# Moving constants, low weight parts and a residual stage into the turns of two attention stages, with plain transposes and earlier filler products

### What does this kernel compute?

```python
sx = jnp.einsum('bsh,ndh->bnsd', x, hl_w) + hl_b[None, :, None, :]
...
resid = sx[jnp.arange(nh), jnp.arange(nh)]
hn = layernorm(mixed + resid, ln_g, ln_b)
```

### Which lines change?

- The low parts of the split weights are made by GpSimd in the expert stage's turns 33 and 34; the tokenizer makes the first part only. Their two buffers live longer for it.
- The constants of the expert stage are written by GpSimd in ALiBi's turns 3, 4, 5, 33 and 35, those of the Taylor stage in the expert stage's turns 35, 36 and 37. Their tiles are allocated ahead of all stages.
- The block of residual rows is gone. Its statistics, scales, normalised rows, transposes and products stand in ALiBi's turns 32 to 36; the normalising itself is on ScalarE.
- Four turnings that were float32 products with the identity (ALiBi's x, the expert stage's x and z, the mixture's gate) are transpose instructions, with an increment of a semaphore on TensorE ahead of each pair.
- The two bursts of 16 products in ALiBi's turns 4 and 5 are gone; its turns 1 and 2 hold 21 such products each.

```diff
@@ tokenizer, gpsimd
             nc.gpsimd.tensor_copy(w_parts[:, 0], whole[:]).then_inc(parts_set, 1)
-            pool.wait_ge(parts_set, 2)
-            nc.gpsimd.tensor_tensor(rest[:], whole[:], w_parts[:, 0], ALU.subtract).then_inc(parts_set, 1)
-            pool.wait_ge(parts_set, 3)
-            nc.gpsimd.tensor_copy(w_parts[:, 1], rest[:]).then_inc(parts_set, 1)
-            nc.gpsimd.tensor_copy(w_parts[:, 2], w_parts[:, 0]).then_inc(parts_set, 1)
-            pool.wait_ge(parts_set, 5)
-            nc.gpsimd.tensor_tensor(w_parts[0:C, 2], rest[0:C], w_parts[0:C, 1], ALU.subtract).then_inc(parts_set, 1)
@@ alibi_attention, gpsimd, body(t, par)
+                if isinstance(t, int) and t == 3:
+                    expert_queries()
+                if isinstance(t, int) and t == 4:
+                    expert_keys()
+                if isinstance(t, int) and t == 5:
+                    expert_masks()
                 if valid(t - 1):
                     spread_keys(t - 1, odd)
                 if valid(t - 3):
                     causal(t - 3, 1)
+                if isinstance(t, int) and t == B:
+                    residual_rstds()
+                if isinstance(t, int) and t == B + 1:
+                    expert_values()
+                if isinstance(t, int) and t == B + 3:
+                    expert_zeros()
@@ alibi_attention, tensor
-                if isinstance(u, int) and u in WARM_AT:
-                    for _ in range(WARM):
-                        nc.tensor.matmul(R[:], w_parts[:, 0, 0:128], w_parts[:, 0, 128:640], start=True, stop=True)
...
+                pe.sem_inc(sem["settled"], 1)
                 for h in range(HALVES):
-                    last = nc.tensor.matmul(X[:, 1, h * P:(h + 1) * P], xn[:, h].rearrange("p a c -> p (a c)"),
-                                            ident[0:P, 0:P], start=True, stop=True)
+                    last = nc.tensor.transpose(X[:, 1, h * P:(h + 1) * P], xn[:, h].rearrange("p a c -> p (a c)"),
+                                               ident[0:P, 0:P])
...
+            def keep_busy(n):
+
+                for _ in range(n):
+                    nc.tensor.matmul(O[:], w_parts[:, 0, 0:128], w_parts[:, 0, 128:640], start=True, stop=True)
...
+                filling = isinstance(t, int) and t in (1, 2)
+                if isinstance(t, int) and t == 1:
+                    keep_busy(12)
                 if isinstance(t, int) and t == 2:
+                    keep_busy(12)
                     pe.wait_ge(sem["consts"], CONSTS)
                     pe.wait_ge(sem["cleared"], CLEARED)
...
                 if valid(t - 1):
                     transposed_x(t, t - 1)
+                if filling:
+                    keep_busy(3)
...
                     project_v(t, par)
+                if filling:
+                    keep_busy(3)
...
                     project_qk("wk", odd)
+                if filling:
+                    keep_busy(3)
...
+                if isinstance(t, int) and t == B + 3:
+                    residual_transposed()
+                if isinstance(t, int) and t == B + 4:
+                    residual_projected()
+
+            def residual_transposed():
+                pe.wait_ge(sem["xn_ready"], B + 1)
+                pe.wait_ge(sem["r_used"], 4 * B)
+                pe.wait_ge(sem["q_used"], 2 * B)
+                pe.sem_inc(sem["settled"], 1)
+                for i in range(ROWS):
+                    dst = R[0:C, i * P:(i + 1) * P] if i < 4 else X[0:C, 1, (i - 4) * P:(i - 3) * P]
+                    last = nc.tensor.transpose(dst, res_xn[:, i, :], ident[0:P, 0:P])
+                last.then_inc(sem["r_full"], 1)
+
+            def residual_projected():
+                pe.wait_ge(sem["xT_used"], B + 2)
+                pe.wait_ge(sem["t_used"], 2 * U * B)
+                for i in range(ROWS):
+                    last = nc.tensor.matmul(T[0:P, 1, i * D:(i + 1) * D], res_xT[:, i, :],
+                                            w("hl", C)[:, (i // HALVES) * D:(i // HALVES + 1) * D], start=True, stop=True)
+                last.then_inc(sem["r_full"], 1)
@@ expert_attention
-    residual_rows(env, residual)
...
@@ expert_attention, gpsimd, body(t, par)
+                if isinstance(t, int) and t == B + 1:
+                    weight_parts_low()
+                if isinstance(t, int) and t == B + 2:
+                    weight_parts_last()
+                if isinstance(t, int) and t == B + 3:
+                    taylor_masks()
+                if isinstance(t, int) and t == B + 4:
+                    taylor_temperatures()
+                if isinstance(t, int) and t == B + 5:
+                    taylor_fills()
@@ expert_attention, tensor
+            def turn(t, name, rows, src):
+
+                before = use_before(t, name)
+                if before:
+                    pe.wait_ge(sem[before[0]], before[1])
+                pe.sem_inc(sem["settled"], 1)
+                for h in range(HALVES):
+                    last = nc.tensor.transpose(X[0:rows, h * P:(h + 1) * P], src(h), ident[0:P, 0:P])
                 last.then_inc(sem[name + "_full"], 1)
...
-                        fill(t, "xT", by_halves(C, P, lambda h: xn[:, h, :], lambda h: ident[0:P, 0:P]))
+                        turn(t, "xT", C, lambda h: xn[:, h, :])
@@ expert_attention and taylor_attention, tensor, scalar, vector
-            pe.wait_ge(sem["consts"], CONSTS)
@@ mixture, tensor
+                    pe.sem_inc(fence, 1)
                     for h in range(HALVES):
-                        last = nc.tensor.matmul(GT[0:E, h * P:(h + 1) * P], gate[p][:, h, :], ident[0:P, 0:P],
-                                                start=True, stop=True)
+                        last = nc.tensor.transpose(GT[0:E, h * P:(h + 1) * P], gate[p][:, h, :], ident[0:P, 0:P])
                     last.then_inc(gateT_full, 1)
```

More of the change, by code:

```diff
@@ L45 @@
 TS = float(TD) ** 0.25
-TS2, TS4 = TS * TS, TS ** 4
+DIST = TD // 2 + 1
+F = DIST * TD
+HC = 128 // F
+CHUNKS = [(a, min(HC, TH - a)) for a in range(0, TH, HC)]
+V1 = TD + 1
 WEIGHTS = {}
@@ L93, in build @@
         env = dict(nc=nc, stream=stream, w=w, ident=ident, identb=identb, ones=ones,
-                   neg_half=neg_half, residual=residual, w_parts=w_parts)
+                   neg_half=neg_half, residual=residual, w_parts=w_parts, whole=whole, rest=rest,
+                   expert=expert_tiles(nc, ctx), taylor=taylor_tiles(nc, ctx))
         tokenizer(env, x_t, tok_w, weights, wsb)
@@ L99, in build, with expert_tiles, sb, two @@
         mixture(env, out)
+def expert_tiles(nc, ctx):
+    def sb(name, shape, dt=F32):
+        return ctx.enter_context(nc.sbuf_tensor("ex_" + name, shape, dt))
+    def two(name, shape, dt=F32):
+        return [sb(f"{name}{i}", shape, dt) for i in range(2)]
+    return dict(
+        one_row=sb("one_row", [128, 1]), eye=sb("eye", [128, 128], BF16), maskA=sb("maskA", [128, 128], BF16),
+        maskB=sb("maskB", [128, 64], BF16), ewkb=sb("ewkb", [128, NH, 128], BF16), ewqb=sb("ewqb", [128, NE * 128], BF16),
+        vals=two("vals", [128, 2, NH, 32]), negmaxA=two("negmaxA", [128, 128], BF16),
+        negmaxB=two("negmaxB", [128, 160], BF16), zn=two("zn", [P, HALVES, 2, C]), sxT=two("sxT", [128, 192]),
+        kT=two("kT", [128, 192]), qTb=two("qTb", [128, NE, 192], BF16), z=sb("z", [P, HALVES, 2, C]),
+        h1m=sb("h1m", [C + 1, N]), glog=sb("glog", [P, HALVES, NE + 1, NH, NE]))
+def taylor_tiles(nc, ctx):
+    def sb(name, shape, dt=F32):
+        return ctx.enter_context(nc.sbuf_tensor("ta_" + name, shape, dt))
+    def two(name, shape, dt=F32):
+        return [sb(f"{name}{i}", shape, dt) for i in range(2)]
+    return dict(
+        qkn=two("qkn", [P, HALVES, 2 * C + 1]), mask2=sb("mask2", [HC * F, HC, V1]), twice=sb("twice", [HC * F, HC, V1]),
+        mask1=sb("mask1", [C + 1, TH, V1]), mask_kv2=sb("mask_kv2", [HC * F, TH, V1]), temp2=sb("temp2", [HC * F, TH]),
+        v1=two("v1_", [P, HALVES, TH, V1]), least=sb("least", [P, HALVES, 16]),
+        kk=two("kk", [P, HALVES, len(CHUNKS) * HC, DIST, TD]), qT=two("qT", [C + 1, N]), xT=two("xT", [C + 1, N]),
+        yT=two("yT", [C + 1, N]))
 def clear_semaphores(nc, sems):
@@ L404, in alibi_attention @@
     nc, stream, w = env["nc"], env["stream"], env["w"]
-    ident, neg_half, w_parts = env["ident"], env["neg_half"], env["w_parts"]
+    ident, neg_half, w_parts, residual = env["ident"], env["neg_half"], env["w_parts"], env["residual"]
     U = HEADS // QUAD
@@ L490, in _ @@
         def _(pool):
+            ex = env["expert"]
             count = [0]
@@ L527, in constants, with expert_queries @@
                 assert count[0] == CONSTS, count
+            def expert_queries():
+                const(nc.gpsimd.tensor_copy(ex["ewqb"][:], w("ewq")))
+                const(nc.gpsimd.memset(ex["one_row"][:], 0.0))
+                for n in range(NH):
```

(119 more changed lines are left out.)

177 lines of the change are left out of this document (36 added, 141 removed).

### What does the profiler show before the change?

How to read it: one execution, slowest core, us unless ns; L and a number is a source line. 1 busy time by engine, 2 the same in 40 slices (tenths; PEclk the granted TensorE clock), 3 DMA queues, 4 the chain that set the end, 5 groups by cost and what they waited for, 6 DMA issues and landing times. The chain is left out here.

```text
span 1539.9 us, 47398 instructions
## 1 busy us (share of the span) xinstructions
PE 1359.4 (88%) x16310; PEld 979.1 (64%) x16310; DVE 1048.6 (68%) x3423; ACT 804.5 (52%) x2165; POOL 732.7 (48%) x1499
## 2 busy tenths in 40 slices
PE   1299999999649999999999999983499999799997
PEld 1155555555426666666666666652389998699996
DVE  5346666666515778887887888775457777288886
ACT  2445555555216666666666666641335544466663
POOL 2545555555233545555555555543545554354540
PEclk9999999999769999999999999995589999699998
DMA  3000000000000000000000000000000000000000
GB/s 143 0 2 2 0 0 0 0 0 0 1 1 2 2 2 1 0 0 0 0 0 0 0 0 0 0 1 0 1 1 0 0 0 1 1 7 5 10 9 12
DMA packets 6981, 7.93 MB, mean 5 GB/s; under 512 B 6272, under 2 KB 6272, under 8 KB 6784
## 3 DMA queue, kind: packets, MB, share of 16 engines
q1 hardware_dynamic: 6912, 7.02, 1.4%
HBM read 5.48 MB, written 1.54 MB: 5 GB/s over the span
## 5 line engine op out<-in xcount | busy, mean ns | idle before, releaser
L1108 POOL TENSOR_SCALAR_AFFINE_SELECT ex_pT<-ex_pT 128x512 f32<-128x512 f32 (+1 forms) x256 | 127.1, 520 | 203.3 <-ACT ex_pT L1319 196.7
L1384 DVE TENSOR_REDUCE ex_negmaxA<-ex_R 128x4 bf16<-128x512 f32 x128 | 88.6, 692 | 48.1 <-PE ex_R L1158 47.0
L2189 ACT ACTIVATE mo_hT<-mo_H,mo_b 128x188 f32<-128x188 f32 x256 | 86.2, 418 | 57.6 <-PE mo_H L2115 57.5
L1299 ACT ACTIVATE ex_pT<-ex_T 128x496 f32<-128x496 f32 x128 | 74.8, 584 | 64.7 <-PE ex_T L1196 63.8
L1761 POOL TENSOR_TENSOR ta_kk<-ta_ext 94x320 f32<-94x320 f32 x64 | 60.5, 963 | 98.6 <-DVE ta_qkn L1959 98.6
L1098 POOL TENSOR_TENSOR ex_zrstd<-ex_zvar,neg_half 94x16 f32<-94x16 f32 x34 | 100.5, 2956 | 2.8
L736 ACT ACTIVATE al_pT<-al_T 128x496 f32<-128x496 f32 x128 | 75.1, 587 | 50.1 <-PE al_T L628 50.1
L2125 PE MATMUL mo_Y<-wsb,mo_hT 128*94 128x64 f32 x1024 | 96.0, 248 | 0.2 <-DVE mo_weighted L2253 0.2
L2125 PEld LDWEIGHTS mo_Y<-wsb,mo_hT 128*94 128x94 f32 x1024 | 91.0, 164 | 0.4 <-issue 0.3
L551 POOL TENSOR_SCALAR_AFFINE_SELECT al_pT<-al_pT 128x512 f32<-128x512 f32 (+1 forms) x128 | 63.5, 519 | 54.4 <-ACT al_pT L736 32.8
L840 DVE RECIPROCAL al_rec<-al_O 128x188 f32<-128x188 f32 x64 | 84.7, 1323 | 4.3 <-PE al_O L645 4.3
(11 more groups left out here) (363 smaller groups left out, 4055.4 us busy)
## 6 DMA issues: line engine op xcount, KB each, us to landing
tok_xin<-x_t SPq DMA_DIRECT2D x4, 760.0 KB, 7.8
wsb<-weights SPq DMA_DIRECT2D x1, 2308.0 KB, 13.9
out<-stream SPq DMA_DIRECT2D x16, 94.0 KB
tok_par<-tok_w SPq DMA_DIRECT2D x1, 4.5 KB, 1.6
```

The lines of the kernel that those rows point to most:

```text
L1108: nc.gpsimd.affine_select(out=view, in_=view, compare_op=ALU.is_ge, fill=0.0, base=shift, pattern=[[0, NH], [1, cols]], channel_multiplier ...
L1299: nc.scalar.activation(pT[e % 2][:, 2:4, :], T[:, 2:4, 0:PAIR], ACT.Exp).then_inc(sem["tB_used"], 1)
L1384: red(negmaxA[e % 2][:, D::32], R[:, 0, :].rearrange("p (n s) -> p n s", n=NH), AX.X, ALU.max, negate=True)\
L2189: nc.scalar.activation(hT[p][:, e, :], HB[e // 2 % 2][:, (e % 2) * N:(e % 2 + 1) * N], ACT.Gelu, bias=b1[:, e:e + 1]).then_inc(h_ready, 1)
```

### What were the times without the change?

| what | us |
|---|---|
| median of 3 runs | 1546.78 |
| the profiled execution | 1542.01 |
| its span in the trace | 1539.9 |
| TensorE busy, whole span | 1359.4 (88%) |
| TensorE busy in 200 to 300 us (ALiBi's loop) | 98.85 of 100 |
| TensorE busy in 600 to 800 us (expert loop) | 197.15 of 200 |
| TensorE busy in 420 to 440 us | 3.68 of 20 |
| TensorE busy in 1080 to 1120 us | 21.20 of 40 |
| TensorE busy in 1400 to 1500 us (mixture) | 100.00 of 100 |

### What did the forecast say?

TensorE was taken to bound the loops of ALiBi, the expert stage and the mixture (busy 98 to 100%), while stage borders count in full. Savings of 5 + 7 - 2 + 21 + 8 + 19 = 58 us gave 1489 us, range 1472 to 1508.

### Did it help?

New time over old: 0.9523, so faster.

The changed kernel takes 1471.47 us (median of 4 runs, 1471.23 to 1474.11), the kernel before 1546.91 us (median of 4, 1541.25 to 1548.23): a ratio of 0.9523, with a 95% interval of 0.9497 to 0.9549. The two profiled executions took 1542.01 and 1471.36 us, so their traces (spans 1539.9 and 1469.6 us) hold 70.3 of the 75.4 us; where the other 5 lie is told with the last experiment.

The account below looks back on a forecast made before the run.

Parts of the forecast that it names:

- Borders: Between ALiBi and the expert stage 21 us off; before Taylor's stage, constants moved into GpSimd's idle time, 8 us off.
- Weight parts: At the tokenizer's end, where GpSimd splits weights until 62.1 us: 5 us off with one split left.
- Late bursts: ALiBi's turns 4 and 5: two bursts of 3.6 us each stand where TensorE is always busy, 7 us off.
- Early products: ALiBi's turns 1 and 2: 42 products partly fill idle time and partly delay the projections, 2 us back.
- Turnings: Transposes for products, four times in each of 32 rows: some 0.19 us saved each, less a fifth, 19 us off.
- The rival: ALiBi's loop: without late bursts the clock falls back, costing 68 us, about 1557 us; chance of slower by over 0.5% 0.03.

Follow-up runs that it names:

- the last experiment: The kernel before, run again with no edit for a second profile: 1549.66 us (median of 10 runs), the profiled execution 1552.3 us.

### Why was the prediction nearly right, and what it mis-sized?

Forecast were 1489 us with a range of 1472 to 1508; measured are 1471.47 us, half a microsecond below the low end. The direction and most of the places were right; the forecast saving of 58 us was 17.4 us short of the measured 75.4.

**The main cause of the gain is that serial work at the stage borders went into turns in which its engines had time to spare.** With the expert stage's constants alone put back at its start, its border grew by 13.2 us; with the residual block and Taylor's constants put back, the two borders grew by 9.9 and 8.7 us. Together that is 31.8 of the 70.3 us between the profiles. The second cause is the turnings: as products again they made the trace 24.6 us longer outside Taylor's stage. The third is the early products, and the weight parts bring almost nothing.

- **Borders.** Forecast: 21 us at the first (25.7 us of serial work less a border of 1.5 and a remainder of 3), 8 at the second. Measured: 23.1 and 8.7. Right in mechanism; of the first border the residual's remainder and the change of stage together are 2.9 us, not 4.5.
- **Weight parts.** Forecast: 5 us off at the tokenizer's end, with no price where they went. Measured by a kernel with the split put back in the tokenizer: the move gained 5.9 us there and lost 4.9 at the expert stage's end, a net of 1.0 us. This step failed: idle time of GpSimd was taken for free, without a look at what VectorE did meanwhile. There one VectorE instruction grew from 1.18 to 3.30 us (0.42 with GpSimd idle) beside GpSimd's subtraction, and another from 0.34 to 2.28. Taylor's constants, a little later in the same drain, are small and cost nothing.
- **Late bursts.** Forecast: 7 us off, as two bursts of 3.6 us stood where TensorE is always busy. The turn-5 burst shows by itself between ALiBi's first and third addition to the stream: 3.6 us less, 0.3 of that from the turnings. For both bursts there is the kernel without any unused product: up to the third addition it took 7.6 us less than the second profile of the kernel before, in which the slow pace lasted about as long, and 0.5 of that is the turnings', so the 7 us were about right. Against the first profile it took only 1.0 us less, as the pace had risen 16 us sooner there.
- **Early products.** Forecast: they cost 2 us. This step failed in sign. Without any unused product in ALiBi the kernel took 1480.7 us, 9.2 more than with the early ones, and the trace puts 8.0 us ahead of ALiBi's first addition. The forecast counted only the time that they occupy; it had the two paces in its rival (1.00 and 0.59 us for the same four products) and did not ask what the first turns would gain from the faster one. The first 12 of them fill a wait and cost nothing.
- **Turnings.** Forecast: 0.19 us for each of 4 in 32 rows, less a fifth, 19 us. The step that failed is "at full clock that is some 0.19 us saved": the 0.37 us saved at half clock were simply halved, from the durations of a small turning that stood alone. With all four as products again the trace was 24.6 us longer outside Taylor's stage: 20.2 in the expert stage, 4.3 in ALiBi, 0.1 in the mixture. In the full expert loop the distance to the next start fell by 0.21 and 0.31 us, and each of the two turnings was worth 0.30 us a row. In ALiBi 0.15 us a row came of it. In the mixture nothing did: two rows take 12.0 us with products and 12.1 with transposes, as TensorE then waits for VectorE to free a bank. That 24.6 stands so near to 19 is partly luck: the 0.15 us forecast for each turning was half of what the expert stage's two gave, right for ALiBi's, and too much for the mixture's.
- **The rival**, that the clock falls back in ALiBi's loop without late bursts, fell: with no unused product at all two rows still take 19.52 us, as in the changed kernel.
- **The base.** Some 5 us of the 75.4 are not in the pair of profiles. A second profile of the kernel before was 10.3 us longer than the first, 6.6 in ALiBi's start and 5.5 in Taylor's end (other stretches gave 1.8 back). The changed kernel's early products end the first variation: in all five profiles that have them, ALiBi's first addition comes 41.6 to 42.2 us behind its first statistics, against 47.4 and 53.9 in the two of the kernel before. The second is untouched, and which kernels or executions get the short stage isn't settled: of the eight profiles three have it, the changed kernel's and the first of the kernel before among them. That most runs of the kernel before have the long one and all four of the changed kernel the short one, which would give the 5 us, is only inferred.

What the causes add up to: 8.5 us for the products in ALiBi (9.0 in its first two stretches less 0.5 of the turnings), 31.8 for the borders, 24.6 for the turnings and 1.0 for the weight parts make 65.9 of 70.3 us. Some 2 us in the expert loop, 1.5 in the mixture and 0.9 elsewhere were not traced to any part; the mixture took 212.5 to 214.4 us in the five kernels with a part undone, so its 1.5 may be no more than the difference between executions. The 17.4 us by which the forecast fell short are then 7.9 in its terms, 4.4 untraced and 5.1 outside the pair of profiles.

### What carries over to other kernels?

Serial constants and small one-off blocks at a stage border cost their full time here, and a few microseconds of them fit unseen into turns of a pipelined loop whose engine is half idle. Before moving wide elementwise work onto GpSimd's idle time, look at what VectorE does in the same microseconds: here 5.9 us gained in one place came back as 4.9 lost in another. Price a saved instruction by the distance to the next start in the loop where it stands, and check which engine is next in line, since a turning's saving was worth 0.30 us a row in one loop and nothing in another. The distance is a first price only: for one of the expert turnings it fell by 0.21 us, and the loop gave 0.30.

### What did the runs show of the hardware?

- TensorE starts slow in this kernel, and the trace's granted clock does not show it. The first stretches of every kernel here read 1.00 (2.4 GHz), yet four products of 188 columns take 1.00 us there and 0.59 us later. The row of the kernel without unused products, with products at the slow pace in it:

```profile
87.00:92.00 5.00, 5.00 (x44) 1.84 (x44) 0.70 (x1) 3.09 (x8) 3.07 (x8) 1.00 0.00 0
```

  The Trainium skill ("TensorE: Matmul & The Clock Gate", section "Seeing it yourself") warns that the recorded clock events were seen to be unreliable on trn2; the trace agrees, so a duration of a known product is the better witness.
- Twelve products of 512 columns right at ALiBi's start, with TensorE waiting anyway, brought the fast pace at its first useful product; without them it came 34 us later, at 98 us, though TensorE was busy for 4.45 to 5 of every 5 us from 77 us on. In two executions of the kernel before, the fast pace came 24 us and about 40 us behind ALiBi's first statistics.
- The same kernel differed by 6.6 us in one stage and by 5.5 in another between two executions, through the moment at which the clock rose or fell.
- VectorE instructions with two SBUF operands were held up by GpSimd's: 3.30 us instead of 1.18 for 94x256 elements beside a subtraction of 128x1032, 2.28 instead of 0.34 for 64x188 beside one of 64x1032.
